# A prologue rearranged in a two-layer graph kernel: first quarter of xT ahead of W2, wider parameter products, fewer warm-up products

## The chip, the core and the metric

The kernel runs on one core of one Trainium2 chip. The metric is the device time of one execution in microseconds (us). TensorE is called PE below, VectorE DVE, ScalarE ACT, GpSimd POOL and SyncE SP, as in the profile.

## The reference

There are eight batches of x (1024 x 256) and adj (1024 x 1024). A first graph layer is followed by a layer normalisation, and a second one by another:

```
Xw = X @ Wv + bv;  sj = Xw @ aw[:d];  si = Xw @ aw[d:]
e = leaky_relu(sj[None, :] + si[:, None] + ab, 0.2)
alpha = A * exp(e);  T = alpha / rowsum(alpha)
H = X @ Wk[0] + bk[0] + (T X) @ Wk[1] + bk[1] + (T T X) @ Wk[2] + bk[2]
x1 = layernorm(X + relu(H))
q, k = split(x1 @ W_qk.T);  v = x1 @ W_v.T
w = softmax(sum((q k^T / 8) * adj, axis=-1));  out = layernorm(x1 + w * v)
```

## The kernel before

All five engines run programs written out by hand, with semaphores between them. A loop over "slots" overlaps three batches: in slot s the front of batch f = s is made (xT, weights, attention factors, the matrix a), the back of batch f - 1 (two hops through a, then queries, keys and scores) and the tail of batch f - 2. Slot 0 has only a front; this is the prologue, and nothing of it is overlapped with another batch. The order of work on each engine is the order of the code.

Products are made in two parts: each operand is split in a high part (a cast to float32r) and a low part (the rest), and `mm3` makes three products of them, lines 1163 to 1165: hi by hi, hi by lo, lo by hi. The high parts are cast by ACT, the low parts are mostly subtracted by POOL (`xt_lo`, `w10_lo`, `a_lo`), that of W2 by DVE.

What happens in slot 0, in order:

- SP loads Wv0T (`s_par_u`), W2 (`s_par_w2`), the four quarters of xT (`s_xt`), W10, and then the units of adjT. ACT loads the small vectors `vec_cols` (`s_par_v`).
- PE runs 4 warm-up products of the identity with itself (each is two instructions in the profile, being plain float32), then the parameter product u = Wv0 @ aw in four products that are 2 columns wide (L1178), the constant c in a product 1 column wide (L1183), and 5 more warm-up products (L1171). It then waits for `s_w2_ready`.
- ACT casts W2 to `w2_hi` (L579) and then the four quarters of xT to `xt_hi` (L712). DVE subtracts `w2_lo` in one instruction (L847), and puts u, times six coefficients, beside it in `w2_hi` and `w2_lo` (L852, L856), which is `s_w2_ready`. POOL subtracts `xt_lo` by quarters (L510), after it has waited for `w2_lo`.
- PE makes eight tiles of x @ W2 with the logits beside them (`xw2_tile`, 128x262). For each tile DVE adds the constants (L868, `logit`), ACT takes the exponential (L593, `factor`) and scales the tile to the high part of `y_cat` (L597), and DVE makes the low part (L873). Tiles 4 to 7 wait until DVE has done tiles 0 to 3 (`y_lo_done`), as there are four PSUM banks. ACT casts the two halves of W10 in between (L583).
- PE spreads factors over rows with transposes, `si_rows` for tiles 0 to 3 and for tiles 4 to 7 (L1220), and then makes eight tiles of x @ W10 (`xw10`, 128x512).
- DVE makes the 16 units of alpha (L883), ACT their high part (L624), POOL their low part `a_lo` (L450).

Slot 1 begins with the first hop on PE, in `hop1_pair` (L1233). Later in it POOL makes the low part of `z_cat` (L520), and PE transposes `si_pad` (L1214) after four of these.

Of the kernel before, what the change touches and what calls it, by code (L numbers as in the profile page):

```python
# [18 lines left out]
def bass_gnn_pair(nc, xT, x, adj, adjT, vecs, Wv0T, Wk2, Wk10, bk, WqkT, WvT, out):  # L19
# [32 lines left out]
    with ExitStack() as ctx:  # L52
        def sb(name, shape, dt=F32):
            return ctx.enter_context(nc.sbuf_tensor(name, shape, dt))
# [27 lines left out]
        ident = sb("ident", [P, P])  # L82
        ones = sb("ones", [P, P])
        neg_half = sb("neg_half", [P, TPH])
        vec_cols = sb("vec_cols", [P, 3 * DC + 1])
        c_prod = sb("c_prod", [P, 2 * DC + 1])
        c_rows = sb("c_rows", [P, 1])
        c_add = sb("c_add", [P, LC])
# [173 lines left out]
        def nth(batch, per_batch, c):  # L262

            return batch * per_batch + c
# [31 lines left out]
        flat_xn = xn[:, :, :].rearrange("p a b -> p (a b)")  # L296
        wv0_T = flat_xn[:, 0:DC * D].rearrange("p (c n) -> p c n", c=DC)
        bk_rows = flat_xn[:, 1280:1280 + K * D]
        u_psum = hop[0][:, 0:2 * DC].rearrange("p (c a) -> p c a", c=DC)
        c_psum = hop[1][:, 0:1]  # L300
        WARM_UP = (4, 5)
        N_REST = 3
        COEF = (1.0 - SLOPE, SLOPE, SLOPE - 1.0, -1.0, 0.0, -SLOPE)
        U_OF = (0, 0, 1, 1, None, 0)
# [4 lines left out]
        def _(sp):  # L309
# [52 lines left out]


            load_weights(((wv0_T, Wv0T),), s_par_u)
            load_weights(((w2_raw, Wk2),), s_par_w2)

            def slot(s, front, back, tail):
                f, g, t = s, s - 1, s - 2
                if front:
                    if has_prior(f - 1):  # L370
                        sp.wait_ge(s_adjs[SR - 1], nth(f - 1, 16 * (SU // SR), 0))
                    for c in range(XC):
                        load_xt(f, c)
                    if not has_prior(f):
                        load_weights(((w10_raw, Wk10),), s_par_w10)
                    for u in range(XC):
                        load_adj_a(f, u)
                if back:
                    for v in range(XC):
                        load_adj_s(g, front, v)  # L380
                if not front and not back:
                    rows = out[t].rearrange("(n p) d -> p n d", p=P)
                    for i in (2, 3):
                        sp.wait_ge(out_done, nth(t, NT, 2 * i - 2))
                        sp.dma_start(rows[:, 2 * i:2 * i + 2, :], v_sb[:, 2 * i:2 * i + 2, :]).then_inc(s_last, 16)
                    sp.wait_ge(last_dve, 2)
                    sp.dma_start(rows[:, 2:4, :], v_sb[:, 2:4, :]).then_inc(s_last, 16)
                    return
                for h in range(NH):
                    tiles = slice(h * TPH, (h + 1) * TPH)  # L390
                    if tail:

                        sp.wait_ge(out_done, nth(t, NT, (h + 1) * TPH))
                        sp.dma_start(out[t].rearrange("(n p) d -> p n d", p=P)[:, tiles, :],
                                     v_sb[:, tiles, :]).then_inc(s_out[h], 16)
                    if back:
                        if not tail:
                            sp.wait_ge(s_w2_ready, 1)
                            sp.wait_ge(s_bias, 2)
                        sp.dma_start(xn[:, tiles, :],  # L400
                                     x[g].rearrange("(n p) d -> p n d", p=P)[:, tiles, :]).then_inc(s_xn[h], 16)
                    if front and h == 0:
                        if back:
                            spread_si(f, 0)
                        for u in range(XC, 8):
                            load_adj_a(f, u)
                if front:
                    if back:
                        spread_si(f, 1)
                    for u in range(8, MR):  # L410
                        load_adj_a(f, u)
                    if not has_prior(f):
                        load_weights(((wqk_raw, WqkT), (wvT_raw, WvT)), s_par_rest)
                        sp.dma_start(bk_rows, bk.rearrange("(o k) d -> o (k d)", o=1).to_broadcast([P, K * D]))\
                            .then_inc(s_par_rest, 16)
                if back:
                    for v in range(XC, SR):
                        load_adj_s(g, front, v)
                if front:
                    for u in range(MR, UNITS):  # L420
                        load_adj_a(f, u)
                if back:
                    for v in range(SR, SU):
                        if front:
                            load_adj_s(g, front, v)
                        else:
                            load_adj_last(g, v)
# [7 lines left out]
        def _(pool):  # L435
# [66 lines left out]
            def slot(s, front, back, tail):  # L502
                f, g, t = s, s - 1, s - 2
                if front:
                    if not has_prior(f):
                        pool.wait_ge(s_w2_lo, 1)
                    for c in range(XC):
                        pool.wait_ge(xt_hi_done, nth(f, XC, c + 1))
                        cols = slice(c * XCW, (c + 1) * XCW)
                        TT(xt_lo[:, :, cols], stage[:, c, :].rearrange("p (c n) -> p c n", c=DC),  # L510
                           xt_hi[:, :, cols].bitcast(F32), ALU.subtract).then_inc(xt_lo_done, 1)
                    if not has_prior(f):
                        for c in range(DC):
                            pool.wait_ge(s_w10_hi, c + 1)
                            TT(w10_lo[:, c, :], w10_raw[:, c, :], w10_hi[:, c, :].bitcast(F32), ALU.subtract)\
                                .then_inc(s_w10_ready, 1)
# [57 lines left out]
        @block.scalar  # L574
        def _(act):

            act.dma_start(vec_cols[:, :], vecs).then_inc(s_par_v, 16)
            act.wait_ge(s_par_w2, 16)
            nc.scalar.copy(w2_hi[:, :, 0:D], w2_raw).then_inc(s_w2_hi, 1)  # L579

            def w10_hi_copy(c):
                act.wait_ge(s_par_w10, 16)
# [122 lines left out]
            def slot(s, front, back, tail):  # L705
                f, g, t = s, s - 1, s - 2
                if front:
                    if has_prior(f):
                        act.wait_ge(xw10_done, nth(f - 1, NT, NT))
                    for c in range(XC):  # L710
                        act.wait_ge(s_xt[c], nth(f, 16, 16))
                        nc.scalar.copy(xt_hi[:, :, c * XCW:(c + 1) * XCW],  # L712
                                       stage[:, c, :].rearrange("p (c n) -> p c n", c=DC)).then_inc(xt_hi_done, 1)

                for it in range(NT):
                    if back:
# [103 lines left out]
        def _(dve):  # L820
# [6 lines left out]
                dve.wait_ge(s_setv, n_set[0])  # L827


            step(V.memset(ones[:, :], 1.0))  # L830
            V.memset(q_lo[E:P, :].bitcast(F32), 0.0).then_inc(s_pad, 1)
            V.memset(w2_hi[:, :, D + 4].bitcast(F32), 0.0)
# [3 lines left out]
            V.memset(c_add[:, 4:5], 0.0)  # L836

            dve.wait_ge(s_par_v, 16)
            V.tensor_copy(c_prod[:, 2 * DC:], vec_cols[:, 3 * DC:])
            for a in range(2):  # L840
                last = V.tensor_tensor(c_prod[:, a * DC:(a + 1) * DC], vec_cols[:, a:2 * DC:2],
                                       vec_cols[:, 2 * DC:3 * DC], ALU.mult)
            step(last)
            V.tensor_reduce(c_rows[:, :], c_prod[:, :], AX_X, ALU.add).then_inc(c_rows_done, 1)

            dve.wait_ge(s_w2_hi, 1)
            V.tensor_tensor(w2_lo[:, :, 0:D], w2_raw, w2_hi[:, :, 0:D].bitcast(F32), ALU.subtract).then_inc(s_w2_lo, 1)  # L847

            dve.wait_ge(u_done, 1)
            for k, (a, coef) in enumerate(zip(U_OF, COEF)):  # L850
# [3 lines left out]
            for k, (a, coef) in enumerate(zip(U_OF, COEF)):  # L854
                if a is not None:
                    last = V.scalar_tensor_tensor(w2_lo[:, :, D + k], u_psum[:, :, a], coef,  # L856
                                                  w2_hi[:, :, D + k].bitcast(F32), ALU.mult, ALU.subtract)
            last.then_inc(s_w2_ready, 1)
            dve.wait_ge(c_done, 1)
            for k in (0, 1, 5):  # L860
                last = V.tensor_scalar(c_add[:, k:k + 1], c_psum, COEF[k], None, ALU.mult)
# [296 lines left out]
        def _(pe):  # L1158
# [12 lines left out]
                    mm(misc[:, 384:384 + P], ident[:, :], ident[:, :], start=True, stop=True)  # L1171

            warm_up(WARM_UP[0])
            pe.wait_ge(s_par_v, 16)
            pe.wait_ge(s_par_u, 16)
            for c in range(DC):
                for k in range(DC):
                    last = mm(u_psum[:, c, :], wv0_T[:, k, c * P:(c + 1) * P], vec_cols[:, 2 * k:2 * k + 2],  # L1178
                              start=(k == 0), stop=(k == DC - 1))
            last.then_inc(u_done, 1)  # L1180
            pe.wait_ge(s_setv, 1)
            pe.wait_ge(c_rows_done, 1)
            mm(c_psum, ones[:, :], c_rows[:, :], start=True, stop=True).then_inc(c_done, 1)  # L1183
            warm_up(WARM_UP[1])
            pe.wait_ge(s_w2_ready, 1)

            def xw2_tile(f, tail, nt):
# [11 lines left out]
                    pe.wait_ge(xw_copied, nth(f - 1, NT, NT))  # L1199
                rows = slice(nt * P, (nt + 1) * P)  # L1200
                for c in range(DC):
                    last = mm3(bank(U_XW2 + nt)[:, 0:D + LC], xt_hi[:, c, rows], xt_lo[:, c, rows],
                               w2_hi[:, c, :], w2_lo[:, c, :], c == 0, c == DC - 1)
                last.then_inc(xw2_done, 1)
# [158 lines left out]
            def slot(s, front, back, tail):  # L1363
# [26 lines left out]
                if front:  # L1390
                    for nt in range(NT):
                        if back and nt == NT - 2:
                            si_four_rows(f, 0)
                        xw2_tile(f, tail, nt)
                    if not back:
                        si_rows(f, 0)
                        si_rows(f, 1)
                if back:
                    for it in range(NT):
# [5 lines left out]
                            si_four_rows(f, 1)  # L1405

                if front and not back:
                    for nt in range(NT):
                        xw10(f, back, nt)
                if back and front:  # L1410
                    x1_transpose(g, front, 0)
# [77 lines left out]
```

## Time and profile before

| | us |
|---|---|
| median of 3 runs | 671.02 (670.59 to 671.51) |
| profiled execution | 670.64 |
| its span, first to last instruction | 668.8 |
| PE busy | 654.3 (98% of the span) |
| DVE / ACT / POOL busy | 439.8 / 355.9 / 393.0 |

The span is what the trace shows; the profiled execution took 1.84 us more than that around it. PE is busy nearly all the time, so the places where it is not, or where it does work that is not the kernel's, are at both ends.

### The profile page before, as it was taken

How to read it: one execution, taken by the hardware profiler on the slowest of the kernel's cores; microseconds unless marked ns; L12 is line 12 of the kernel's file. 1: busy time of each engine (PE TensorE's matmuls, PEld its weight loads, DVE VectorE, ACT ScalarE, POOL GpSimd, SP SyncE). 2: the span in 40 equal slices, each digit the busy share in tenths (PEclk: the TensorE clock that was granted, in tenths of full speed). 3: DMA queues.
4: the chain of work that ended last, by engine and by line, in shares of the span. 5: the costliest groups of instructions: out<-in, count | busy, mean ns of one | idle time of the engine just before them, and what ended most of it. 6: DMA issues, size and time to landing. Idle time of an engine off the chain costs nothing.

```text
span 668.8 us, 14815 instructions
## 1 busy us (share of the span) xinstructions
PE 654.3 (98%) x4778; PEld 621.3 (93%) x4778; DVE 439.8 (66%) x1348; ACT 355.9 (53%) x863; POOL 393.0 (59%) x444
## 2 busy tenths in 40 slices
PE   8999999999999999999999999999999999999992
PEld 8899989999899988999889998999989999899982
DVE  5726775767748687477775677666776657756396
ACT  6914683356734476263842748526584256823253
POOL 5995778417873288534875257842668427754323
PEclk9999999999999999999999999999999999999997
DMA  8525617254361634528154371535616255131701
GB/s 311 178 96 181 197 53 245 83 175 174 89 227 63 234 111 125 188 73 272 63 157 157 113 260 51 182 116 180 213 46 214 99 179 199 60 129 64 252 1 63
DMA packets 63355, 98.16 MB, mean 147 GB/s; under 512 B 5673, under 2 KB 25825, under 8 KB 63329
## 3 DMA queue, kind: packets, MB, share of 16 engines
q1 hardware_dynamic: 62912, 97.57, 44.1%
q8 instruction: 14, 0.23, 0.1%
q10 hardware_dynamic: 416, 0.27, 0.1%
q14 instruction: 13, 0.10, 0.0%
HBM read 89.39 MB, written 8.42 MB: 146 GB/s over the span
## 4 chain that ended last, share of the span: by engine, by line
PE 96%; ACT 1%; DVE 1%; DMA 0%; issue 0%; POOL 0%; DVEq 0%
PE hop L1163 9%; PE hop L1165 9%; PE hop L1164 9%; PE hop L1248 9%; PE hop L1247 9%; PE hop L1249 8%; PE gen L1163 8%; PE gen L1165 8%; PE gen L1164 8%; PE misc L1165 2%; PE si_b L1360 2%; PE misc L1163 2%; PE misc L1164 2%; PE hop L1360 2%; PE si_b L1361 2%; PE hop L1361 2%
## 5 line engine op out<-in xcount | busy, mean ns | idle before, releaser
L450 POOL TENSOR_TENSOR a_lo<-m_unit,a_hi 128x512 fp32r<-128x512 f32 x128 | 164.1, 1297 | 32.1 <-ACT a_hi L624 21.0
L1163 PE MATMUL hop<-z_cat,a_hi 128*128 128x256 f32 x512 | 144.8, 283 | 0.0
L1165 PE MATMUL hop<-z_cat,a_lo 128*128 128x256 f32 x512 | 144.1, 281 | 0.0
L1164 PE MATMUL hop<-z_cat,a_hi 128*128 128x256 f32 x512 | 144.0, 281 | 0.0
L1248 PE MATMUL hop<-y_cat,a_hi 128*128 128x258 f32 x480 | 136.0, 283 | 0.0
L1247 PE MATMUL hop<-y_cat,a_hi 128*128 128x258 f32 x480 | 135.8, 283 | 0.0
L1249 PE MATMUL hop<-y_cat,a_lo 128*128 128x258 f32 x480 | 134.3, 280 | 0.0
L541 POOL TENSOR_TENSOR xn<-xw,xn 128x256 f32<-128x256 f32 x63 | 46.4, 737 | 90.1 <-ACT xw L752 90.1
L1164 PEld LDWEIGHTS hop<-z_cat,a_hi 128*128 128x128 f32 x512 | 96.4, 188 | 0.0
L1163 PEld LDWEIGHTS hop<-z_cat,a_hi 128*128 128x128 f32 x512 | 96.4, 188 | 0.0
L1165 PEld LDWEIGHTS hop<-z_cat,a_lo 128*128 128x128 f32 x512 | 96.4, 188 | 0.0
L1249 PEld LDWEIGHTS hop<-y_cat,a_lo 128*128 128x128 f32 x480 | 91.4, 190 | 0.0
L1248 PEld LDWEIGHTS hop<-y_cat,a_hi 128*128 128x128 f32 x480 | 90.6, 189 | 0.0
L1247 PEld LDWEIGHTS hop<-y_cat,a_hi 128*128 128x128 f32 x480 | 90.2, 188 | 0.0
L883 DVE SCALAR_TENSOR_TENSOR m_unit<-si_b,factor,m_unit 128x512 f32<-128x512 f32 x128 | 88.8, 740 | 0.2 <-DMA m_unit<-adjT_dram 0.2
L520 POOL TENSOR_TENSOR z_cat<-xw,z_cat 128x256 fp32r<-128x256 f32 x64 | 46.6, 737 | 72.0 <-ACT z_cat L720 70.9
L720 ACT CAST z_cat<-xw 128x256 fp32r<-128x256 f32 x64 | 25.9, 408 | 115.8 <-DVE xw L1023 115.8
L624 ACT CAST a_hi<-m_unit 128x512 fp32r<-128x512 f32 x128 | 79.5, 635 | 1.3 <-DVE m_unit L883 1.1
L752 ACT ACTIVATE xw<-xw 128x256 f32<-128x256 f32 x63 | 26.2, 417 | 90.2 <-DVE xw L1093 90.2
L1093 DVE SCALAR_TENSOR_TENSOR xw<-hop,rinv,xw 128x256 f32<-128x256 f32 x64 | 30.9, 482 | 64.8 <-PE hop L1165 64.8
L1163 PE MATMUL gen<-w_hi,xt_hi 128*128 128x512 f32 (+1 forms) x208 | 73.3, 353 | 0.0
L1165 PE MATMUL gen<-w_hi,xt_lo 128*128 128x512 f32 (+1 forms) x208 | 71.3, 343 | 0.0
(212 smaller groups left out, 1530.2 us busy)
## 6 DMA issues: line engine op xcount, KB each, us to landing
m_unit<-adjT_dram SPq DMA_DIRECT2D x128, 256.0 KB, 4.7
stage<-adj_dram SPq DMA_DIRECT2D x120, 256.0 KB, 4.5
stage<-xT_dram SPq DMA_DIRECT2D x32, 256.0 KB, 3.8
xn<-x_dram SPq DMA_DIRECT2D x16, 512.0 KB, 4.9
out_dram<-v_sb SPq DMA_DIRECT2D x14, 512.0 KB, 3.3
xw<-si_dram SPq DMA_DIRECT2D x14, 256.0 KB, 3.7
m_unit<-adj_dram SPq DMA_DIRECT2D x8, 256.0 KB, 6.5
out_dram<-v_sb SPq DMA_DIRECT2D x3, 256.0 KB, 2.1
```

What stands on the lines that cost most here:

```text
L450: TT(a_lo[:, jt, cols], m_unit[:, u % MR, :], a_hi[:, jt, cols].bitcast(F32), ALU.subtract)\
L520: TT(z_cat[:, it, D:2 * D], xw[:, it, 0:D], z_cat[:, it, 0:D].bitcast(F32), ALU.subtract)\
L541: TT(xn[:, it, :], xw[:, it, D:2 * D], xn[:, it, :], ALU.add).then_inc(res_done, 1)
L624: nc.scalar.copy(a_hi[:, jt, h * HALF:(h + 1) * HALF], m_unit[:, u % MR, :]).then_inc(a_hi_act, 1)
L883: V.scalar_tensor_tensor(m_unit[:, u % MR, :], si_b[h][:, :], factor[:, jt, 0:1], m_unit[:, u % MR, :], ALU.max, ALU.mult).then_inc(m_done, 1)
L1093: V.scalar_tensor_tensor(xw[:, it, D:2 * D], hop[it % 2][:, 0:D], rinv[:, it, 0:1], xw[:, it, D:2 * D], ALU.mult, ALU.add).then_inc(h_done, 1)
L1163: mm(o, l_hi, r_hi, start=first, stop=False)
L1164: mm(o, l_hi, r_lo, start=False, stop=False)
L1165: return mm(o, l_lo, r_hi, start=False, stop=last)
L1247: mm(o[:, 0:YL], a_hi[:, jt, rows], y_cat[:, jt, 0:YL], start=(jt == 0), stop=False)
L1248: mm(o[:, 0:YL], a_hi[:, jt, rows], y_cat[:, jt, YL:2 * YL], start=False, stop=False)
L1249: last = mm(o[:, 0:YL], a_lo[:, jt, rows], y_cat[:, jt, 0:YL], start=False, stop=(jt == NT - 1))
```

## The change

It touches slot 0 alone.

1. SP issues the first quarter of xT before W2; ACT casts it before W2 too, and POOL subtracts its low part without waiting for `w2_lo`. The wait for `w2_lo` now stands before POOL's second quarter.
2. `w2_lo` is made in two instructions, one for each half of the contraction, after the columns of u instead of ahead of them; PE waits for each half at tile 0.
3. The products for u are 128 columns wide (`vec_cols` is padded and memset beyond its loaded columns, and each product reads 128 columns from an offset of 0 or 2); of the result only the first two columns are used. The product for c is 128 wide too.
4. The warm-up products are 5 and 3 instead of 4 and 5.
5. The first `xw10` tile is placed between the two `si_rows`.

```diff
-        vec_cols = sb("vec_cols", [P, 3 * DC + 1])
+        vec_cols = sb("vec_cols", [P, P + 2 * DC])
-        u_psum = hop[0][:, 0:2 * DC].rearrange("p (c a) -> p c a", c=DC)
+        u_wide = hop[0][:, 0:DC * P].rearrange("p (c a) -> p c a", c=DC)
+        u_psum = u_wide[:, :, 0:2]
+        c_wide = hop[1][:, 0:P]
-        WARM_UP = (4, 5)
+        WARM_UP = (5, 3)
...
             load_weights(((wv0_T, Wv0T),), s_par_u)
+            load_xt(0, 0)
             load_weights(((w2_raw, Wk2),), s_par_w2)
...
-                    if not has_prior(f):
-                        pool.wait_ge(s_w2_lo, 1)
                     for c in range(XC):
+                        if c == 1 and not has_prior(f):
+                            pool.wait_ge(s_w2_lo, DC)
...
+                        if c == 0 and not has_prior(f):
+                            w2_hi_copy()
...
+            V.memset(vec_cols[:, 3 * DC + 1:], 0.0)
             step(V.memset(ones[:, :], 1.0))
...
-            dve.wait_ge(s_w2_hi, 1)
-            V.tensor_tensor(w2_lo[:, :, 0:D], w2_raw, w2_hi[:, :, 0:D].bitcast(F32), ALU.subtract).then_inc(s_w2_lo, 1)
...
             last.then_inc(s_w2_ready, 1)
+            dve.wait_ge(s_w2_hi, 1)
+            for c in range(DC):
+                V.tensor_tensor(w2_lo[:, c, 0:D], w2_raw[:, c, :], w2_hi[:, c, 0:D].bitcast(F32), ALU.subtract)\
+                    .then_inc(s_w2_lo, 1)
...
-                    last = mm(u_psum[:, c, :], wv0_T[:, k, c * P:(c + 1) * P], vec_cols[:, 2 * k:2 * k + 2],
+                    last = mm(u_wide[:, c, :], wv0_T[:, k, c * P:(c + 1) * P], vec_cols[:, 2 * k:2 * k + P],
...
-            mm(c_psum, ones[:, :], c_rows[:, :], start=True, stop=True).then_inc(c_done, 1)
+            mm(c_wide, ones[:, :], c_rows[:, :].to_broadcast([P, P]), start=True, stop=True).then_inc(c_done, 1)
...
                 for c in range(DC):
+                    if nt == 0 and not has_prior(f):
+                        pe.wait_ge(s_w2_lo, c + 1)
...
                         si_rows(f, 0)
+                        xw10(f, back, 0)
                         si_rows(f, 1)
...
-                    for nt in range(NT):
+                    for nt in range(1, NT):
                         xw10(f, back, nt)
```

The first place is the start of PE's program, up to the first products of tile 0 of x @ W2. Before (`ident` is the identity, `hop` a PSUM bank, `xn` holds Wv0T here, the words in brackets are the semaphores waited for):

```order
L1171 MATMUL misc<-ident 128x128 [waits s_const]
L1171 MATMUL misc<-ident 128x128 x3
L1178 MATMUL hop<-vec_cols,xn 128x2 [waits s_par_u,s_par_v]
L1178 MATMUL hop<-vec_cols,xn 128x2 x3
L1183 MATMUL hop<-c_rows,ones 128x1 [waits c_rows_done,s_setv]
L1171 MATMUL misc<-ident 128x128 x5
L1163 MATMUL gen<-w_hi,xt_hi 128x262 [waits xt_lo_done,s_w2_ready]
```

The same place in the changed program, where the line numbers are some ten higher:

```order
L1180 MATMUL misc<-ident 128x128 [waits s_const]
L1180 MATMUL misc<-ident 128x128 x4
L1188 MATMUL hop<-vec_cols,xn 128x128 [waits s_par_u,s_par_v,s_setv]
L1188 MATMUL hop<-vec_cols,xn 128x128 x3
L1193 MATMUL hop<-c_rows,ones 128x128 [waits c_rows_done,s_setv]
L1180 MATMUL misc<-ident 128x128 x3
L1172 MATMUL gen<-w_hi,xt_hi 128x262 [waits s_w2_lo,xt_lo_done,s_w2_ready]
L1173 MATMUL gen<-w_lo,xt_hi 128x262
L1174 MATMUL gen<-w_hi,xt_lo 128x262
L1172 MATMUL gen<-w_hi,xt_hi 128x262 [waits s_w2_lo]
```

One warm-up product moved ahead of the products for u, two are gone behind them, and tile 0 waits for each half of `w2_lo`.

The second place is on PE too, between x @ W2 and x @ W10. Before:

```order
L1220 MATMUL si_b<-ident,factor 128x128 [waits factor_done]
L1220 MATMUL si_b<-ident,factor 128x128 x3
L1220 MATMUL si_b<-ident,factor 128x128 [waits factor_done]
L1220 MATMUL si_b<-ident,factor 128x128 x3
L1163 MATMUL gen<-w_hi,xt_hi 128x512 [waits s_w10_ready,y_lo_done]
L1164 MATMUL gen<-w_lo,xt_hi 128x512
L1165 MATMUL gen<-w_hi,xt_lo 128x512
L1163 MATMUL gen<-w_hi,xt_hi 128x512 [waits s_w10_ready]
```

After:

```order
L1232 MATMUL si_b<-ident,factor 128x128 [waits factor_done]
L1232 MATMUL si_b<-ident,factor 128x128 x3
L1172 MATMUL gen<-w_hi,xt_hi 128x512 [waits s_w10_ready,y_lo_done]
L1173 MATMUL gen<-w_lo,xt_hi 128x512
L1174 MATMUL gen<-w_hi,xt_lo 128x512
L1172 MATMUL gen<-w_hi,xt_hi 128x512 [waits s_w10_ready]
L1173 MATMUL gen<-w_lo,xt_hi 128x512
L1174 MATMUL gen<-w_hi,xt_lo 128x512
L1232 MATMUL si_b<-ident,factor 128x128 [waits factor_done]
L1232 MATMUL si_b<-ident,factor 128x128 x3
```

The six products of the first W10 tile now stand ahead of the second four transposes.

The third place is the start of SP's queue of loads (`stage` takes xT, `xw` takes W2 and then W10). Before:

```order
L361 DMA xn<-Wv0T_dram 128x512
L361 DMA xw<-Wk_dram 128x512
L317 DMA stage<-xT_dram 128x512 x4
L361 DMA xw<-Wk_dram 128x1024
L327 DMA m_unit<-adjT_dram 128x512 x12
```

After:

```order
L363 DMA xn<-Wv0T_dram 128x512
L319 DMA stage<-xT_dram 128x512
L363 DMA xw<-Wk_dram 128x512
L319 DMA stage<-xT_dram 128x512 x3
L363 DMA xw<-Wk_dram 128x1024
L329 DMA m_unit<-adjT_dram 128x512 x12
```

The first quarter of xT and W2 have changed places; nothing else in the queue moved.

## Rows read from the trace of the kernel before

**Rows 1.** The page: the span and PE's busy time, its share, and its instructions.

```profile
span 668.8 us, 14815 instructions
...
PE 654.3 (98%) x4778; PEld 621.3 (93%) x4778; DVE 439.8 (66%) x1348; ACT 355.9 (53%) x863; POOL 393.0 (59%) x444
```

**Rows 2.** Waits of PE over the whole run (total us, times, longest).

```profile
PE misc L1171 <- POOL neg_half L442: 1.5, 1, 1.5
...
PE misc L1382 <- DVE w_max L1153: 0.5, 1, 0.5
```

**Rows 3.** The chain that ended last, first 18 us (start us, us, what).

```profile
3.67 1.86 PE hop L1178 x8
...
5.96 2.34 PE misc L1171 x10
...
9.65 0.22 ACT factor L593
```

**Rows 4.** PE's instructions in time (start us, us, line, xcount, idle before).

```profile
1.54 2.08 PE L1171 MATMUL misc<-ident 128*128 128x128 f32 x8 [1.54 <-POOL neg_half L442]
...
8.02 0.56 PE L1163 MATMUL gen<-w_hi,xt_hi 128*128 128x262 f32 x1
...
8.59 0.42 PE L1165 MATMUL gen<-w_hi,xt_lo 128*128 128x262 f32 x1
8.81 0.36 PE L1163 MATMUL gen<-w_hi,xt_hi 128*128 128x262 f32 x1
...
9.13 0.29 PE L1165 MATMUL gen<-w_hi,xt_lo 128*128 128x262 f32 x1
9.25 0.28 PE L1163 MATMUL gen<-w_hi,xt_hi 128*128 128x262 f32 x1
...
15.56 0.65 PE L1220 MATMUL si_b<-ident,factor 128*128 128x128 f32 x4 [0.54 <-ACT factor L593]
15.97 0.47 PE L1163 MATMUL gen<-w_hi,xt_hi 128*128 128x512 f32 x1
...
26.97 0.28 PE L1233 MATMUL hop<-y_cat,a_hi 128*128 128x258 f32 x1
...
54.26 0.27 PE L1214 MATMUL si_b<-ident,si_pad 128*128 128x128 f32 x1
```

**Rows 5.** DVE's instructions in time, the prologue.

```profile
4.76 0.69 DVE L847 TENSOR_TENSOR w_lo<-xw,w_hi 128x512 fp32r<-128x512 f32 x1 [0.63 <-ACT w_hi L579]
...
6.03 0.43 DVE L856 SCALAR_TENSOR_TENSOR w_lo<-hop,w_hi 128x2 fp32r<-128x2 f32 x5
...
9.45 0.16 DVE L868 TENSOR_TENSOR logit<-gen,c_add 128x6 f32<-128x6 f32 x1 [2.40 <-PE gen L1165]
...
12.86 0.49 DVE L873 SCALAR_TENSOR_TENSOR y_cat<-misc,factor,y_cat 128x256 fp32r<-128x256 f32 x1
```

**Rows 6.** ACT's instructions in time, the prologue.

```profile
5.82 2.52 ACT L712 CAST xt_hi<-stage 128x512 fp32r<-128x512 f32 x4 [1.10 <-DMA stage<-xT_dram]
...
15.91 0.20 ACT L601 CAST y_cat<-factor 128x16 fp32r<-128x16 f32 x1
```

**Rows 7.** POOL's instructions in time, to 56 us.

```profile
6.59 5.00 POOL L510 TENSOR_TENSOR xt_lo<-stage,xt_hi 128x512 fp32r<-128x512 f32 x4 [5.06 <-ACT xt_hi L712]
...
14.14 1.27 POOL L515 TENSOR_TENSOR w_lo<-xw,w_hi 128x512 fp32r<-128x512 f32 x1 [1.17 <-ACT w_hi L583]
...
17.92 15.12 POOL L450 TENSOR_TENSOR a_lo<-m_unit,a_hi 128x512 fp32r<-128x512 f32 x12 [1.51 <-ACT a_hi L624]
...
50.17 5.60 POOL L520 TENSOR_TENSOR z_cat<-xw,z_cat 128x256 fp32r<-128x256 f32 x8
```

**Rows 8.** Loads of xT (first two rows), W2 and W10: issue, then issue to landing.

```profile
L317 SPq DMA_DIRECT2D stage<-xT_dram x4: 424/432/432, 1.7 to 3.1; - x4
...
DMA to landing us min/median/max: 4.1/4.4/4.6
...
L361 SPq DMA_DIRECT2D xw<-Wk_dram x2: 417/424/431, 1.2 to 3.6; - x2
...
DMA to landing us min/median/max: 2.9/4.4/5.8
```

More of the change, by code:

```diff
@@ L371, in slot @@
                         sp.wait_ge(s_adjs[SR - 1], nth(f - 1, 16 * (SU // SR), 0))
-                    for c in range(XC):
+                    for c in range(0 if has_prior(f) else 1, XC):
                         load_xt(f, c)
@@ L575, in _, with w2_hi_copy @@
         def _(act):
-            act.dma_start(vec_cols[:, :], vecs).then_inc(s_par_v, 16)
-            act.wait_ge(s_par_w2, 16)
-            nc.scalar.copy(w2_hi[:, :, 0:D], w2_raw).then_inc(s_w2_hi, 1)
+            act.dma_start(vec_cols[:, 0:3 * DC + 1], vecs).then_inc(s_par_v, 16)
+            def w2_hi_copy():
+                act.wait_ge(s_par_w2, 16)
+                nc.scalar.copy(w2_hi[:, :, 0:D], w2_raw).then_inc(s_w2_hi, 1)
             def w10_hi_copy(c):
@@ L838, in _ @@
             dve.wait_ge(s_par_v, 16)
-            V.tensor_copy(c_prod[:, 2 * DC:], vec_cols[:, 3 * DC:])
+            V.tensor_copy(c_prod[:, 2 * DC:], vec_cols[:, 3 * DC:3 * DC + 1])
             for a in range(2):
@@ L1173, in _ @@
             warm_up(WARM_UP[0])
+            pe.wait_ge(s_setv, 1)
             pe.wait_ge(s_par_v, 16)
```

## The prediction

> **What bounds the kernel now.** I read the page first: the span is 668.8 us and PE is busy 654.3 us of it, 98% [rows 1]. The waits of PE over the whole run come next: it waits 1.5 us for its first operand at the start and at most 0.5 us in any place after the prologue [rows 2]. So from about 16 us to the tail PE runs through, and whatever makes it reach the first hop sooner should make the end come sooner by as much. The first hop's first product starts at 26.97 us [rows 4]; that is the mark by which I measure the change.
>
> Then the chain for the first 18 us, to see what sets that mark. It goes from the products for u (3.67 us) through the ten warm-up instructions (5.96 us, 2.34 us long) to tile 0 of x @ W2 and then to ACT's first exponential at 9.65 us [rows 3]. From there ACT is the bound: it goes with hardly a gap through eight tiles and two casts of W10 and ends at 15.91 + 0.20 = 16.11 us [rows 6], while PE waits 0.54 us for its last exponential before the second transposes [rows 4]. The reader is to see two things. Tile 0 starts at 8.02 us because PE is still in its warm-up products: its operands were there before, `w2_ready` at 6.03 + 0.43 = 6.46 us [rows 5] and, shortly, the first `xt_lo` at 6.59 + 5.00/4 = 7.84 us [rows 7]. And tile 0 is slow: its products of 262 columns start 0.22 us apart (8.59, 8.81), later ones 0.12 us apart (9.13, 9.25) [rows 4]. 262 columns in 0.22 us is the lower of PE's two clock levels, 1.2 GHz, and 0.12 us the upper, 2.4 GHz; the fall in pace comes at about 9.0 us.
>
> **The change part by part.**
>
> *Wide products for u and c.* The two-column products take 1.86/8 = 0.23 us each and the 128-column warm-ups 2.34/10 = 0.23 us each [rows 3]. At the low clock the width costs nothing. With one more warm-up product ahead (two instructions, 0.46 us), the first group is 10 long and ends near 1.54 + 10 x 0.22 = 3.8 us, about when u could start anyway (3.67), so u is done near 5.7 us instead of 5.53, and its columns on DVE (0.9 us after it, as before: 5.53 to 6.46) near 6.6 us.
>
> *Warm-up.* Behind c, six instructions stand instead of ten. c ends near 6.1 us, issue goes on from about 5.95; at the low pace PE is free at 5.95 + 6 x 0.22 = 7.3 us, at the high one (0.12 us each) from 6.7 us. What the profile does not show is when the clock rises in the new program. Before, PE ran wide products (1.54 to 3.6 us), narrow ones (3.67 to 5.53) and wide ones again, and the pace rose at 9.0 us. Now it streams wide products from 1.54 us on without a gap. Bounds: the clock is up when the new warm-up products start (6.0 us), or where it was (9.0 us). I take the early side, since the narrow products are the only interruption that the old program had and they go. The Trainium skill's page "TensorE: Matmul & The Clock Gate" (section "What's actually happening") says that the low clock is the default and activity releases it, and that the moment of release varies between runs of one kernel. The trace agrees that it starts low; that it varies is not shown by one trace. By that rule either bound could come out in a given run.
>
> *xT first, then W2.* The two transfers have the same size and layout. W2 was issued at 1.20 us and landed after 2.9 us, at 4.1; the first quarter landed 4.1 us after its issue at 1.7, at 5.8 [rows 8], which is where ACT's casts began [rows 6]. Exchanged, the quarter is cast from 4.1 to 4.75 us and W2 from 5.82 to 6.44. ACT's other three casts stay where they were, and end at 5.82 + 2.52 = 8.34 us. POOL makes the first `xt_lo` from 4.8 to 6.1 us, and goes on to the second when both halves of `w2_lo` are there.
>
> *w2_lo in halves.* One instruction over 512 elements takes 0.69 us [rows 5]; a half lies between 0.35 (no fixed cost) and 0.48 us (the 256-element instruction of DVE at 12.86, 0.49 us, reading PSUM). I take 0.4. They stand behind u's columns: 6.6 to 7.0 and 7.35 us. So tile 0 can start at 7.0 to 7.3 us, its second half at 7.35, POOL's second quarter runs from 7.4 to 8.65 us (it was 7.84 to 9.1), the third and fourth to 9.9 and 11.15. Tile 0 then ends near 7.9 us at the high clock, tile 1 takes 0.73 us more, tile 2 may wait about 0.1 us for `xt_lo`.
>
> *ACT's chain.* The first logit is there at 8.1 us, but ACT is in its casts until 8.34. Its chain starts at 8.36 instead of 9.65 us: g = 1.29 us. All that follows on ACT (W10's casts, the exponentials) is back to back and moves by g; W10 landed at 3.56 + 5.8 = 9.4 us [rows 8], and its first cast would start at 9.7, so it just holds. The banks hold as well: `y_lo` of tile 3 ends at 13.35 - 1.29 = 12.06 us [rows 5], tile 7 can start at 12.3. PE ends x @ W2 at 13.0 us, makes four transposes to 13.5, and the first W10 tile.
>
> *W10's first tile between the transposes.* Its second half needs `w10_ready` of POOL, 14.14 + 1.27 = 15.41 us before [rows 7], 14.12 with g. So three of its products run from 13.5 to 14.2, three to 14.9 us, the last exponential (15.5 - 1.29 = 14.2) is past by then, and the second transposes take 0.41 us (15.56 to 15.97 [rows 4]): seven W10 tiles start at 15.3 us. Eight of them took 26.97 - 15.97 = 11.0 us, 1.375 each, so the first hop starts at 15.3 + 7 x 1.375 = 24.93 us. The gain is 26.97 - 24.93 = 2.04 us. In general it is 0.75 + g: this edit alone gives about 0.75 (the wait of 0.54 and what the tile needed of PE behind it).
>
> *Other engines behind that.* POOL's `a_lo` chain starts at 17.92 us and runs without a gap, 1.26 us a unit [rows 7]; it moves by g only, as DVE's units start after ACT's last tile. The first hop on PE needs units one by one; unit 5 is ready at 16.6 + 6.3 = 22.9 us, PE needs it at 27.8. The nearest meeting is later: PE's transpose at 54.26 us [rows 4] needs the fourth `z` low part, 50.17 + 4 x 0.70 = 52.97 [rows 7]. Its slack is 1.29 us and shrinks by 2.04 - 1.29 = 0.75, so it holds. The extra memset on DVE is at the very start, ahead of the load that u waits for until 3.67 us [rows 3].
>
> The sum is 2.04 us. Against the profiled execution that is 670.64 - 2.0 = 668.6 us; the median of the runs lies 0.4 us above that execution, so I forecast 671.0 - 2.0 = 669.0 us.
>
> **The rivals.**
>
> *The clock rises no sooner (9.0 us).* Then warm-ups end at 7.3 us, tile 0's six products start 0.22 us apart and the last ends at 7.3 + 5 x 0.22 + 0.42 = 8.8 us, the first exponential starts at 9.04, g = 0.61 and the gain is 1.36: 669.7 us. For it: the narrow products took as long as wide ones, so they may have counted as much already. Against: PE had then been at work from 1.54 us, with only these in between, and was still slow at 8.8 us.
>
> *POOL holds PE.* If POOL's chain does not come earlier (alpha waits for adjT's transfers, say), the transposes at 54.26 us stop PE once it has gained the 1.29 us of slack: 669.7 us. For it: POOL is already close here, 1.29 us of some 40. Against: its first unit waited for ACT and DVE, not for a transfer [rows 7], and these move with g.
>
> *W2 comes late and blocks ACT's queue; slower.* W2 now lands third, and three casts of xT stand behind its cast on ACT, so each us that it is later than 5.8 takes one from g. The edit turns to a loss when it lands 2.04 us later, at 7.9 us; slower by over 0.2% needs 9.2 us. Nothing lands so late among the four quarters (issue to landing 4.1 to 4.6 us [rows 8]), but W10 took 5.8 us; with that W2 would land at 7.5 us, g = -0.4 and the gain 0.35: 670.7 us. Past that, slower: 672.5 us.
>
> **How the numbers follow.** A measurement of this kernel tells about 0.2% (1.34 us) from no change. Forecast, gain 1.7 to 2.3 us: 0.57. Clock late, gain 1.2 to 1.7: 0.20, of which most is still over 1.34. POOL, or a late W2 in part, gain 0 to 1.3: 0.15. Over 2.3 us: 0.03. Slower: 0.05. The range for 8 in 10 reaches from 668.4 (0.6 us over the sum, for a bit more than I can find and the scatter of a median) to 670.4 us (a gain of 0.6). Faster 0.75, same 0.20, slower 0.05.
>
> **What would show it.** Right: the 262-column products of tile 0 start 0.12 us apart and near 7.0 to 7.3 us; the first exponential near 8.4 us, directly behind ACT's last cast of xT; ACT's `y_cat` end near 14.8 us; no wait on PE before the second transposes; the first hop at 24.9 us; PE without new waits from there. Wrong: a pace of 0.22 us in tile 0; ACT idle before the cast of W2 beyond 5.8 us; a new PE wait for `w10_ready`, or one near 52 us for POOL; or a first hop at 24.9 us and an end that has not moved as far, which would mean that some later stage is not paced by PE.

## The result and the profile after

The changed kernel takes 668.80 us (median of 7 runs, 668.38 to 669.39), the kernel before 671.17 us (7 runs, 670.59 to 671.51). The ratio is 0.9963, with a 95% interval of 0.9954 to 0.9973: 2.4 us faster. The ratios here and below compare fast runs alone, and leave out three executions of the variants that took 713 to 3672 us.

The page first, then PE's waits over the whole run. They answer to [rows 1] and [rows 2].

```profile
span 666.9 us, 14813 instructions
```

```profile
PE misc L1180 <- POOL neg_half L445: 1.5, 1, 1.5
PE misc L1394 <- DVE w_max L1162: 0.5, 1, 0.5
PE misc L1400 <- ACT e_col L730: 0.3, 1, 0.3
```

The span is 1.9 us shorter, and the wait for the last exponential is gone from PE's list; the others are as they were. PE's instructions in time answer to [rows 4] (start us, us, line, xcount):

```profile
1.54 2.50 PE L1180 MATMUL misc<-ident 128*128 128x128 f32 x10 [1.54 <-POOL neg_half L445]
3.84 1.91 PE L1188 MATMUL hop<-vec_cols,xn 128*128 128x128 f32 x8
...
5.97 1.09 PE L1180 MATMUL misc<-ident 128*128 128x128 f32 x6
7.16 0.36 PE L1172 MATMUL gen<-w_hi,xt_hi 128*128 128x262 f32 x1
7.36 0.29 PE L1173 MATMUL gen<-w_lo,xt_hi 128*128 128x262 f32 x1
7.48 0.29 PE L1174 MATMUL gen<-w_hi,xt_lo 128*128 128x262 f32 x1
...
8.78 0.39 PE L1172 MATMUL gen<-w_hi,xt_hi 128*128 128x262 f32 x1
...
15.08 0.60 PE L1232 MATMUL si_b<-ident,factor 128*128 128x128 f32 x4
15.44 0.48 PE L1172 MATMUL gen<-w_hi,xt_hi 128*128 128x512 f32 x1
...
25.07 0.28 PE L1245 MATMUL hop<-y_cat,a_hi 128*128 128x258 f32 x1
...
52.34 0.27 PE L1226 MATMUL si_b<-ident,si_pad 128*128 128x128 f32 x1
```

The reader is to see three things. The eight wide products for u take 1.91 us where the narrow ones took 1.86 [rows 3]. Tile 0's products start 0.12 us apart from the second on (the first step is 0.20), where they were 0.22 us apart [rows 4]. And the first hop starts at 25.07 us instead of 26.97, 1.90 us sooner, as much as the span has lost. ACT's rows answer to [rows 6] and to ACT's row in [rows 3]:

```profile
4.21 0.62 ACT L717 CAST xt_hi<-stage 128x512 fp32r<-128x512 f32 x1 [1.73 <-DMA stage<-xT_dram]
5.43 0.62 ACT L584 CAST w_hi<-xw 128x512 fp32r<-128x512 f32 x1 [0.61 <-DMA xw<-Wk_dram]
6.16 1.99 ACT L717 CAST xt_hi<-stage 128x512 fp32r<-128x512 f32 x3
8.37 0.21 ACT L598 ACTIVATE factor<-logit 128x6 f32<-128x6 f32 x1 [0.23 <-DVE logit L877]
...
14.63 0.20 ACT L606 CAST y_cat<-factor 128x16 fp32r<-128x16 f32 x1
```

W2 and the first quarter have changed places, and ACT's chain of eight tiles runs from 8.37 to 14.83 us instead of 9.65 to 16.11, shifted whole by 1.28 us. DVE's halves of the low part of W2 and its first logit answer to [rows 5], POOL's rows to [rows 7]:

```profile
6.59 0.75 DVE L866 TENSOR_TENSOR w_lo<-xw,w_hi 128x256 fp32r<-128x256 f32 x2
...
8.18 0.16 DVE L877 TENSOR_TENSOR logit<-gen,c_add 128x6 f32<-128x6 f32 x1 [0.24 <-PE gen L1174]
```

```profile
4.91 1.27 POOL L513 TENSOR_TENSOR xt_lo<-stage,xt_hi 128x512 fp32r<-128x512 f32 x1 [3.37 <-ACT xt_hi L717]
7.42 3.79 POOL L513 TENSOR_TENSOR xt_lo<-stage,xt_hi 128x512 fp32r<-128x512 f32 x3 [1.25 <-DVE w_lo L866]
...
48.87 5.60 POOL L523 TENSOR_TENSOR z_cat<-xw,z_cat 128x256 fp32r<-128x256 f32 x8
```

The wait for `w2_lo` now costs POOL 1.25 us, between the first and the second quarter, and its second quarter starts 0.4 us sooner all the same. In slot 1 POOL is 1.30 us ahead of before, PE 1.92 (52.34 against 54.26). Tile 2 of x @ W2 starts on PE at 8.78 us, when POOL's second quarter is done, and from there PE has no gap up to the first hop.

### The profile page after: what moved, and what is told of

Its sections match the earlier page's. It is cut to its first block, busy times and chain, and to the rows that moved or that the text cites. A ratio compares the mean times of both kernels' runs of the same rounds, so it can differ in the third digit from the quotient of the medians.

```text
span 666.9 us, 14813 instructions
## 1 busy us (share of the span) xinstructions
PE 652.9 (98%) x4776; PEld 620.1 (93%) x4776; DVE 439.2 (66%) x1350; ACT 355.7 (53%) x863; POOL 392.6 (59%) x444
## 4 chain that ended last, share of the span: by engine, by line
PE 97%; DVE 1%; ACT 1%; issue 0%; POOL 0%; POOLq 0%; DVEq 0%
PE hop L1172 9%; PE hop L1174 9%; PE hop L1173 9%; PE hop L1260 9%; PE hop L1259 9%; PE hop L1261 8%; PE gen L1172 8%; PE gen L1174 8%; PE gen L1173 8%; PE misc L1174 2%; PE misc L1172 2%; PE misc L1173 2%; PE si_b L1372 2%; PE hop L1372 2%; PE si_b L1373 2%; PE hop L1373 2%
```

## The experiments

My account was: the gain is the shift g of ACT's chain, 1.28 us here, for which tile 0 must start sooner and be fast, and about 0.7 us more from the moved W10 tile, by which PE need not wait for ACT's last exponential; and behind the first hop nothing is gained or lost. Its rivals: one edit is the whole, or the clock is not moved by the width of the products, or POOL takes the gain back. A late W2, the third rival of the prediction, is read from the traces with the new order.

The mark in each trace is the start of the first hop on PE. Medians are of the runs beside those of the kernel before on the same chip, of which the median was 671.4 us each time (671.17 for the changed kernel's row).

| kernel | clock up at about, us | first exponential | first hop | span | ratio to before (95%) |
|---|---|---|---|---|---|
| before | 9.0 | 9.65 | 26.97 | 668.8 | |
| before_again | 10.8 | 9.94 | 27.82 | 669.7 | one execution |
| after | near 6.5 | 8.37 | 25.07 | 666.9 | 0.9963 (0.9954 to 0.9973) |
| after_again | near 4.7 | 8.66 | 25.16 | 667.1 | one execution |
| wide_alone | near 6.3 | 8.88 | 26.23 | 668.5 | 0.9994 (0.9982 to 1.0006) |
| narrow_again | 8.9 | 9.20 | 25.91 | 667.8 | 0.9986 (0.9977 to 0.9996) |
| w10_move_alone | 9.1 | 9.69 | 26.33 | 668.2 | 0.9991 (0.9982 to 1.0001) |
| w10_move_undone | near 5.5 | 8.47 | 25.76 | 667.6 | 0.9974 (0.9962 to 0.9985) |
| order_alone | 11.9 | 9.86 | 28.02 | 669.9 | 0.9994 (0.9984 to 1.0004) |
| order_again | 9.3 | 9.80 | 27.11 | 670.5 | one execution |
| order_undone | near 6 | 9.30 | 25.94 | 667.8 | 0.9981 (0.9969 to 0.9992) |
| warm_5_0 | near 5.3 | 8.71 | 25.27 | 667.2 | 0.9970 (0.9958 to 0.9982) |
| pool_later | near 6.6 | 8.36 | 25.07 | 668.4 | 0.9986 (0.9976 to 0.9996) |
| sooner_start | near 5.3 | 8.65 | 25.33 | 667.2 | 0.9974 (0.9962 to 0.9987) |

The moment of the clock is read from where the spacing of PE's instructions halves. A row has one trace, so a first hop is one execution's, and the interval goes with the medians.

**Wide products alone.** The kernel before with

```diff
-   mm(u_psum[:, c, :], wv0_T[...], vec_cols[:, 2 * k:2 * k + 2], ...)
+   mm(u_wide[:, c, :], wv0_T[...], vec_cols[:, 2 * k:2 * k + P], ...)
```

and the product for c 128 wide in the same way.

> The kernel before with only the 128-column products for u and c. By my account (clock up early, but tile 0 is then held by the low part of xT's first quarter at 7.84 us): the pace of tile 0 is 0.12 us, its start stays near 7.9 us, ACT's first exponential moves from 9.65 to about 9.0, the first hop from 26.97 to about 26.3 us, the time by -0.6 us (ratio 0.999). If the width does nothing for the clock: tile 0 at 0.22 us a product, first hop 26.9 to 27.0, no change of time. If the width were the whole of the change: first hop near 25.1 us, -2 us.

PE's rows around the start of tile 0, and the first hop:

```profile
7.68 0.36 PE L1166 MATMUL gen<-w_hi,xt_hi 128*128 128x262 f32 x1 [0.20 <-POOL xt_lo L512]
7.87 0.28 PE L1167 MATMUL gen<-w_lo,xt_hi 128*128 128x262 f32 x1
7.99 0.28 PE L1168 MATMUL gen<-w_hi,xt_lo 128*128 128x262 f32 x1
...
26.23 0.28 PE L1237 MATMUL hop<-y_cat,a_hi 128*128 128x258 f32 x1
```

As expected, the pace is 0.12 us and what holds tile 0 now is POOL's first quarter; tile 0 starts 0.2 us sooner than expected (7.68), the first hop is within 0.1 us. The first hop is 0.74 us sooner than in the trace of before, about half of what the times can tell. In the trace both rivals, nothing and all, fall; the medians exclude all but not nothing, as their interval reaches 1.0006.

**Narrow products in the changed kernel.** The same edit undone, for u as shown and for c.

```diff
-   mm(u_wide[:, c, :], wv0_T[...], vec_cols[:, 2 * k:2 * k + P], ...)
+   mm(u_psum[:, c, :], wv0_T[...], vec_cols[:, 2 * k:2 * k + 2], ...)
```

> The changed kernel with the products for u 2 columns wide and that for c 1 column wide again, all else as changed. By my account the clock then rises near 9 us as in the kernel before: tile 0 at 0.22 us a product from 7.3 us, first exponential near 9.0, first hop near 25.7 us (25.07 in the changed kernel), time about 0.7 us above the changed kernel, 1.3 below before. If the width does nothing: tile 0 at 0.12 us and first hop at 25.1 us, time as the changed kernel.

```profile
7.89 0.42 PE L1174 MATMUL gen<-w_hi,xt_lo 128*128 128x262 f32 x1
8.11 0.42 PE L1172 MATMUL gen<-w_hi,xt_hi 128*128 128x262 f32 x1
...
25.91 0.28 PE L1245 MATMUL hop<-y_cat,a_hi 128*128 128x258 f32 x1
```

The pace of tile 0 is 0.22 us again and 0.84 us of the 1.90 are lost (0.6 were expected). So it is the width of the products for u and c that brings the early clock, and not the fifth warm-up product ahead of them, which this kernel has too. The two were not widened one at a time.

**The W10 tile moved, alone and undone.**

```diff
                         si_rows(f, 0)
+                        xw10(f, back, 0)
                         si_rows(f, 1)
```

> The kernel before with only the first W10 tile moved between the two groups of transposes. By my account this is worth 0.75 us by itself: PE's wait of 0.54 us is filled, but its second half waits for POOL's low part of W10 at 15.41 us; first hop 26.2 us, time -0.75 us. A rival says that it only exchanges one wait for another (low part of W10 for the exponential) and is worth at most 0.2 us alone: first hop 26.8.

> The changed kernel with both groups of transposes ahead of all W10 tiles again. By my account the wait for the last exponential is back: first hop at 26.97 - 1.29 = 25.7 us (25.07 in the changed kernel), time 0.65 us above the changed kernel, 1.3 below before. If the move does nothing there: first hop 25.1.

Alone:

```profile
26.33 0.28 PE L1233 MATMUL hop<-y_cat,a_hi 128*128 128x258 f32 x1
```

The first hop starts at 26.33 us, 0.64 sooner than before, with no wait for `factor` in PE's list. Its clock rose when that of the trace before did (9.1 and 9.0 us), so the two can be compared; the medians (0.9991, up to 1.0001) don't tell it from nothing. Undone, PE has its wait back, and the first hop is 0.69 us later than in the changed kernel:

```profile
14.37 0.65 PE L1232 MATMUL si_b<-ident,factor 128*128 128x128 f32 x4 [0.44 <-ACT factor L598]
...
25.76 0.28 PE L1245 MATMUL hop<-y_cat,a_hi 128*128 128x258 f32 x1
```

The two values agree: this edit is worth 0.64 to 0.69 us, with the other edits and without them. The rival of 0.2 us falls. Undone, ACT's shift is all that is left (9.65 - 8.47 = 1.18 us), and the first hop has moved by 26.97 - 25.76 = 1.21 us: where the second transposes wait for ACT, the gain is g.

**The new order alone and undone.** Loads, casts, POOL's wait and `w2_lo` in halves as in the change, put into the kernel before; and the other way round.

```diff
+            load_xt(0, 0)
             load_weights(((w2_raw, Wk2),), s_par_w2)
...
-                        pool.wait_ge(s_w2_lo, 1)
+                        if c == 1 and not has_prior(f):
+                            pool.wait_ge(s_w2_lo, DC)
```

> The kernel before with only the first two items of the change: xT's first quarter ahead of W2, and the low part of W2 in halves behind the columns of u. By my account this is worth nothing alone, since PE is in its ten warm-up instructions until 8.0 us and the clock rises at 9: first exponential 9.65, first hop 26.97 us, time as before. A rival says that the new order is the change's core and takes a good part of the 1.9 us by itself: first hop under 26.4 us.

> The changed kernel with the loads, casts and low part of W2 in the order of before; wide products, warm-ups 5 and 3 and the moved W10 tile stay. By my account tile 0 then waits for the low part of xT's first quarter (7.6 to 7.85 us, as in the kernel with wide products alone, where it started at 7.68) and runs at the high clock: first exponential 8.9, first hop 25.6 us against 25.07, time 0.5 us above the changed kernel. If the order does nothing: first hop 25.1. If it is the core: 26 or more.

Alone, the order brings no time that can be told. But its trace shows a first hop at 28.02 us, a full 1 us later than expected, because the slow pace lasted through three tiles (`misc` is the fourth bank):

```profile
11.60 0.42 PE L1171 MATMUL gen<-w_lo,xt_hi 128*128 128x262 f32 x1
11.82 0.37 PE L1172 MATMUL gen<-w_hi,xt_lo 128*128 128x262 f32 x1
12.02 0.29 PE L1170 MATMUL misc<-w_hi,xt_hi 128*128 128x262 f32 x1
12.15 0.28 PE L1171 MATMUL misc<-w_lo,xt_hi 128*128 128x262 f32 x1
...
28.02 0.28 PE L1242 MATMUL hop<-y_cat,a_hi 128*128 128x258 f32 x1
```

Undone in the changed kernel, PE stands before tile 0 for POOL's first quarter:

```profile
8.07 0.36 PE L1166 MATMUL gen<-w_hi,xt_hi 128*128 128x262 f32 x1 [1.25 <-POOL xt_lo L512]
...
25.94 0.28 PE L1237 MATMUL hop<-y_cat,a_hi 128*128 128x258 f32 x1
```

That costs 0.87 us where 0.5 was expected; in this execution the first quarter of xT was cast at 5.89 us, in `wide_alone` at 5.49, and those 0.40 us are the difference. So the order is worth nothing alone that a trace or the times show, and once the clock is early 0.87 us here and about 0.5 by estimate (0.87 - 0.40) with a quarter as early as in `wide_alone`: it takes away the wait that the clock uncovers.

**No warm-up products behind c.**

```diff
-        WARM_UP = (5, 3)
+        WARM_UP = (5, 0)
```

> The changed kernel with no warm-up product behind the product for c. The pace of the warm-ups shows that the clock is up by about 6.3 us, during them. If the work from 1.54 to 6.0 us is enough to raise it, tile 0 starts at 7.1 us at 0.12 us a product, first hop 25.1, time as the changed kernel: the three warm-ups behind c are filler. If PE's idle time from 6.1 to 7.1 us delays the rise, tile 0 goes at 0.22 us a product, first exponential 8.9 to 9.0, first hop near 25.7 us, +0.6 us.

```profile
6.94 0.36 PE L1172 MATMUL gen<-w_hi,xt_hi 128*128 128x262 f32 x1 [1.18 <-DVE w_lo L866]
7.14 0.29 PE L1173 MATMUL gen<-w_lo,xt_hi 128*128 128x262 f32 x1
...
25.27 0.28 PE L1245 MATMUL hop<-y_cat,a_hi 128*128 128x258 f32 x1
```

PE idles 1.18 us and is fast all the same: here the clock was up before the last products for u were done. The three products are filler in such an execution; in the trace of the changed kernel itself, where the clock rose in these very products, leaving them out was not tried, so nothing says that they can always go. Tile 2 starts at 8.99 us here, as POOL's second quarter does not end before 8.94, and the first hop is 0.20 us later than in the changed kernel.

**POOL 2 us later.** Two instructions whose result nobody uses, ahead of the bias sum of slot 0:

```diff
+                pool.wait_ge(s_setv, 1)
+                for i in range(2):
+                    TT(spare[:, i, :], ones[:, 0:TPH], neg_half[:, :], ALU.pow)
                 TT(bias_row[:, :], bk_rows[:, 0:D], bk_rows[:, D:2 * D], ALU.add)
```

> The changed kernel with 2 more instructions on POOL ahead of the bias sum of slot 0, of the kind that takes 1.02 us each elsewhere (power of 128x4 values, result unused): POOL's chain is 2.0 us later from 37 us on. In the changed kernel the fourth low part of z is ready at 51.67 us and PE's transpose that needs it starts at 52.34, 0.67 us of slack. By my account PE is held there: the transpose starts near 53.7 us, the time goes up by 1.4 us and the gain is nearly gone. A rival says that the slack is not what the semaphores say or that PE makes the loss up later: transpose at 52.3 us, or no change of time.

```profile
25.07 0.28 PE L1249 MATMUL hop<-y_cat,a_hi 128*128 128x258 f32 x1
...
53.75 0.30 PE L1230 MATMUL si_b<-ident,si_pad 128*128 128x128 f32 x1 [1.23 <-issue]
```

```profile
50.82 5.60 POOL L527 TENSOR_TENSOR z_cat<-xw,z_cat 128x256 fp32r<-128x256 f32 x8
```

The first hop is where it was, the transpose is at 53.75 us (expected 53.7), and the span is 1.5 us longer: 1.95 us of delay on POOL, less the slack; PE's transpose is 1.41 us later, so the slack was 0.54, of the 0.67 us that lie between the fourth low part and the transpose in the changed kernel. The ratio to before goes from 0.9963 to 0.9986. (The wait is labelled "issue": the profile did not connect it, but only POOL was changed.) The slack is real and what is lost there is not made up.

**The same kernels again.**

> The kernel before once more, to see whether the moment at which its products become fast moves between executions. With the narrow products it was 9.0 us in three traces and 11.9 us in one (the new order alone). By my account it varies for such a program: 9.0 to 12 us, and the first hop comes at 27.0 to 28.1 us with it. If the late one was due to the new order: 9.0 and 26.97 us again.

> The kernel with the new order alone once more, to tell whether the late rise (11.9 us, first hop 28.02) belongs to it. By my account it does not: a rise anywhere from 9 to 12 us, and if at 9.0 a first hop near 26.8 to 27.0 us. If it belongs to the order: 11.9 us and 28.0 again.

> The changed kernel once more. In six traces with wide products the fast pace was there by 5.3 to 7 us. By my account it is again, and the first hop is at 25.0 to 25.3 us. If the moment is as free here as with narrow products, it should once come late: pace 0.22 us in tile 0 and first hop near 25.9.

The kernel before, one more execution:

```profile
10.60 0.41 PE L1165 MATMUL gen<-w_hi,xt_lo 128*128 128x262 f32 x1
10.81 0.32 PE L1163 MATMUL gen<-w_hi,xt_hi 128*128 128x262 f32 x1
10.97 0.28 PE L1164 MATMUL gen<-w_lo,xt_hi 128*128 128x262 f32 x1
...
27.82 0.28 PE L1233 MATMUL hop<-y_cat,a_hi 128*128 128x258 f32 x1
```

The changed kernel, one more:

```profile
3.84 1.48 PE L1188 MATMUL hop<-vec_cols,xn 128*128 128x128 f32 x8
...
8.82 0.39 PE L1172 MATMUL gen<-w_hi,xt_hi 128*128 128x262 f32 x1
...
25.16 0.28 PE L1245 MATMUL hop<-y_cat,a_hi 128*128 128x258 f32 x1
```

The same program before became fast at 9.0 us in one execution and at 10.8 in another, and the first hop moved by 0.85 us with it. In the changed kernel the first exponential is 0.29 us later in the second execution (8.66 us), and the first hop only 0.09: there it follows the start of tile 2, 8.82 against 8.78 us, and not ACT's chain. The six traces with narrow products have it between 8.9 and 11.9 us, the eight with wide ones between about 4.7 and 6.7 us, which is always ahead of tile 0. `order_again` had it at 9.3 us and the first hop at 27.11: the late one did not belong to the order. Its span is long for another reason, a PE wait of 0.85 us before 165.97 us that no other trace has. In the same execution ACT waited 4.46 us for a transfer of si up to 153.80 us, at most 3.01 us in the other thirteen; that the one follows from the other is not shown.

**A start still sooner.**

```diff
-        WARM_UP = (5, 3)
+        WARM_UP = (4, 3)
...
                 mm(o, l_hi, r_hi, start=first, stop=False)
+                if low is not None:
+                    pe.wait_ge(s_w2_lo, low)
...
+            pe.wait_ge(s_w2_hi, 1)
```

> The changed kernel with two small steps more: 4 warm-up products ahead of u instead of 5 (PE is then free at 3.6 us, when the vectors land, instead of 3.84), and tile 0's product of high by high waits for the high part of W2 alone, only the second product for the low part. By my account PE starts tile 0 some 0.2 to 0.4 us sooner (6.7 to 6.9 us), and as PE runs without a gap from there, the first hop comes at 24.8 us instead of 25.07: 0.2 to 0.3 us of 669, which the times cannot tell but the trace can. If the chain behind tile 0 (ACT's casts until 8.2 us, POOL's low parts) holds the gain, PE waits somewhere in 8 to 15 us and the first hop stays at 25.1. If one warm-up product fewer loses the early clock: tile 0 at 0.22 us a product, first hop 25.5 or later.

```profile
6.19 0.62 ACT L584 CAST w_hi<-xw 128x512 fp32r<-128x512 f32 x1 [1.39 <-DMA xw<-Wk_dram]
```

```profile
6.86 0.39 PE L1172 MATMUL gen<-w_hi,xt_hi 128*128 128x262 f32 x1 [0.35 <-ACT w_hi L584]
...
9.03 0.39 PE L1172 MATMUL gen<-w_hi,xt_hi 128*128 128x262 f32 x1
...
25.33 0.28 PE L1247 MATMUL hop<-y_cat,a_hi 128*128 128x258 f32 x1
```

Tile 0 starts at 6.86 us, 0.3 sooner, but tile 2 at 9.03 instead of 8.78 us and the first hop at 25.33, not 24.8. PE now waits for the cast of W2, which landed for 6.19 us in this execution and for 5.43 in that of the changed kernel (5.04 to 6.21 over all traces with the new order), and tile 2 for POOL's second quarter, which stands behind W2's low part. In this execution the step buys nothing, and what it would buy with W2 as early as in the changed kernel's trace is not shown; the landing of W2, and POOL's quarters behind it, are next in line. No version tried beats the changed kernel.

## Why the prediction was right

The forecast was 669.0 us and the median is 668.80, inside the range; the steps, one by one:

*What bounds the kernel.* Right, and the experiments bear it out: in twelve of the fourteen traces the time from the first hop to the end of the span is 641.8 to 642.3 us (before: 668.8 - 26.97 = 641.83; after: 666.9 - 25.07 = 641.83). The other two are `pool_later`, where POOL was delayed, and `order_again`.

*Wide products cost nothing.* Right: 1.91 us for eight (1.86 narrow), each started 0.21 us after the one before with either width; u was ready at 5.79 us, 5.7 was forecast.

*The clock.* The early side was the right one to take, in the changed kernel and in all others with wide products, though the moment is 6.5 us in the changed kernel and 4.7 to 6.7 over all, not 6.0. The late clock as a rival was priced too low: it would leave a gain of 1.36 us by the prediction and leaves 1.06 in `narrow_again`. The row alone could not say so; `narrow_again` against the changed kernel does. The Trainium skill's "TensorE: Matmul & The Clock Gate" ("What's actually happening") has the moment vary between runs of a kernel. Here it did, 9.0 and 10.8 us for one program, but with wide products from the start the variation ended before tile 0.

*The loads.* The first quarter was cast at 4.21 us (forecast 4.1), W2 at 5.43 (forecast 5.82). The rival in which W2 comes late did not occur: over nine traces with the new order ACT's cast of it began at 5.04 to 6.21 us, far from the 7.9 at which the edit would turn to a loss.

*The halves of `w2_lo`.* Right: 0.75 us for two, tile 0 at 7.16 us (forecast 7.0 to 7.3), POOL's second quarter at 7.42 (7.4).

*ACT's chain.* The number is right, 8.37 us and g = 1.28 where 8.36 and 1.29 were forecast, but in part by luck. The forecast had the logit ready at 8.1 us and ACT in its casts until 8.34. In the trace W2 was cast 0.4 us sooner and ACT was free at 8.15, and it then waited 0.23 us for the logit, which DVE finished at 8.34. The two misses cancel; in `after_again` ACT's casts do hold it, and g is 0.99.

*The W10 tile between the transposes.* The mechanism is right, the size was 0.1 us too large: 0.62 us in the changed kernel (1.90 - 1.28), 0.64 alone, 0.75 forecast. The seven tiles start at 15.44 us instead of 15.3, as tile 2 waits for `xt_lo` until 8.78 us (8.65 forecast) and PE runs without a gap from there. This is where the formula "0.75 + g" stops: with the tile in the gap, PE no longer waits for ACT at all. In the changed kernel's two traces, `pool_later`, `warm_5_0` and `sooner_start` the first hop comes 16.3 us after the start of tile 2 (8.77 to 9.03 us), while the first exponential lies anywhere from 8.36 to 8.71. The changed kernel's first hop is set by POOL's second quarter of `xt_lo`, behind the low part of W2, and by PE's own work.

*POOL behind.* Right: 0.54 us of slack was forecast (1.29 - 0.75). It is 52.34 - 48.87 - 4 x 0.70 = 0.67 by the rows, and `pool_later` shows 0.54.

*The step that missed* is the last one, "the median of the runs lies 0.4 us above that execution". I carried this distance over to the changed kernel. There it is 0.1 us (668.71 in the profiled execution, 668.80 in the median). The likely reason lies in the kernel before: its profiled execution had its clock up at 9.0 us, early for that program, while another has it at 10.8 and a first hop 0.85 us later. In the trace the gain is 1.90 us; in the medians it is 2.4, and the clock's moment in the kernel before is large enough for the difference. The variants point the same way: with narrow products and an early clock in the trace the median lies 0.74 us (`narrow_again`) and 1.04 us (`w10_move_alone`) above the profiled execution, with a late one 0.3 below it (`order_alone`), with wide products 0.1 to 0.4 above. How often the clock is late in the runs whose trace was not kept is not shown, so this cause stays argued.

## What to carry to other kernels

Look at the pace of the first real products, not at the column of the granted clock, to see whether PE has started fast; and try small products of the start-up 128 columns wide, also where two would do: at the low clock they took no longer here. When the products that were hidden behind warm-up become fast, what is next in line shows, and an edit that is worth nothing alone (the order of loads here) is then worth a quarter to nearly half of the gain. When a number comes out right, check that the wait that was to set it did: here ACT's chain moved as forecast and was no longer what PE waited for. And one profiled execution is one draw: where a start-up event moves between executions, the distance of the median from the profile is part of the effect.

## What was not expected of the hardware

In the first microseconds the profile's granted clock reads as full in every stretch, although the spacing of 262-column products shows the lower level, 1.2 GHz, up to 9 us. The stretch from 8 to 10 us of before (PE, PEld, DVE, ACT and POOL busy, granted clock, DMA):

```profile
8.00:10.00 2.00, 2.00 (x15) 2.00 (x15) 0.16 (x1) 0.66 (x3) 2.00 (x2) 1.00 0.92 259
```

Six narrow-product traces became fast at 8.9 to 11.9 us, eight wide-product ones at about 4.7 to 6.7 us. Two pairs differ in this width alone (with the padding that it needs), before and `wide_alone` (9.0 and 6.3 us), `narrow_again` and after (8.9 and 6.5 us), and the narrow products keep PE as busy in the record as the wide ones. And PE standing idle for 1.18 us after the rise (`warm_5_0`) did not bring the slow pace back.
